# GpSimd waits for the landing of every second group's row gathers in a graph-network kernel

## What was changed

After the four gathers of every second group of a block (q = 1 and q = 3), GpSimd waits until all four of that group's gathers have landed, and adds one to the semaphore `passed`, which nothing waits for. This happens in all three passes, 104 times in each. No gather, buffer or other wait is changed.

```diff
                         for j in range(S4):
                             nc.gpsimd.indirect_dma_start(
                                 G[:, q, j, 0:w], None, table,
                                 bass.IndirectOffsetOnAxis(STAGE[:, u, q * S4 + j:q * S4 + j + 1], 0))\
                                 .then_inc(s["gath"][q], 16)
+                        if q % 2:
+                            wait(pool, s, "gath", (b + 1) * 16 * S4, q)
+                            gated(pool, passed)
```

## The computation

```python
# layer 0 (pass "diff")
h = features @ W_neigh.T + b_neigh
h_src = h[src]
edge_feats = jnp.abs(h[dst] - h_src)
seg_sum = jax.ops.segment_sum(concat([h_src, edge_feats]) @ W_edge.T + b_edge, dst, n)
# layer 1, twice (passes "att0" and "att1")
att = jnp.einsum('ehd,ehd->eh', q[dst], k[src]) / scale
ex = jnp.exp(clip(att, -50, 50) - m[dst])
msg = (v[src] * alpha[:, :, None]).reshape(-1, D)
aggr = jax.ops.segment_sum(msg, dst, num_segments=n)
# layers 2 and 3: convolutions, here products with a dense adjacency matrix
agg = jax.ops.segment_sum(h[src], dst, num_segments=n)
...
```

## Where the time went without the edit

| what | value |
|---|---|
| median of 3 runs | 8543.87 us (8541.23 to 8553.88) |
| the profiled execution | 8526.94 us, span 8525.1 us |
| PE busy | 6242.3 us (73%) |
| DVE busy | 4874.3 us (57%) |
| ACT busy | 3171.5 us (37%) |
| POOL busy | 2490.9 us (29%) |
| gathers, first pass | 832, from 1615.9 to 3020.2 us |
| gathers, second and third pass | 1664, from 3367.0 to 6770.6 us |

### Its profile

How to read it: one execution, slowest core, us unless ns; L and a number is a source line. 1 busy time by engine, 2 the same in 40 slices (tenths; PEclk the granted TensorE clock), 3 DMA queues, 4 the chain that set the end, 5 groups by cost and what they waited for, 6 DMA issues and landing times. The chain is left out here.

```text
span 8525.1 us, 132579 instructions
## 1 busy us (share of the span) xinstructions
PE 6242.3 (73%) x30617; PEld 4121.2 (48%) x30618; DVE 4874.3 (57%) x14510; ACT 3171.5 (37%) x6201; POOL 2490.9 (29%) x2518
## 2 busy tenths in 40 slices
PE   7997998577777765666666665566656579999988
PEld 3443444365555654444444454444444454444433
DVE  9999888666666656666666646666666540100000
ACT  2552554255555532444444442444444330000000
POOL 0000000266555611555555501555555400000000
PEclk9999999789888886777777786777777789999999
DMA  0000000144444431555454501444444517777799
GB/s 15 0 0 0 0 0 15 61 139 136 135 134 135 137 64 58 162 158 158 159 160 158 154 26 60 145 146 147 146 144 148 136 40 290 291 272 287 286 378 390
DMA packets 445521, 1166.23 MB, mean 137 GB/s; under 512 B 93566, under 2 KB 156606, under 8 KB 413148
## 3 DMA queue, kind: packets, MB, share of 16 engines
q1 hardware_dynamic: 336652, 891.04, 28.1%
q0 software_dynamic: 106496, 272.79, 12.8%
q10 hardware_dynamic: 2256, 0.89, 0.0%
HBM read 759.01 MB, written 404.15 MB: 136 GB/s over the span
## 5 line engine op out<-in xcount | busy, mean ns | idle before, releaser
L666 POOL DMA_INDIRECT ACC<-tab_kv,STAGE x1664 | 1623.7, 976 | 2126.7 <-DVE SCR L1732 753.1
L1187 ACT ACTIVATE PS<-PS,X 128x512 f32<-128x512 f32 x1456 | 967.6, 665 | 1429.2 <-remote 821.1
L872 PE MATMUL PS<-ITEM 128*128 128x512 f16 x1456 | 672.4, 462 | 848.3 <-ACT PS L1187 669.3
L733 PE MATMUL PS<-Q 128*128 128x416 f16 x6464 | 1174.5, 340 | 93.1 <-DVE Q L1475 93.1
L1679 DVE TENSOR_TENSOR ACC<-ACC,PS 128x137 f32 (+1 forms) x2288 | 749.1, 327 | 797.4 <-remote 387.8
L860 PE MATMUL PS<-SCR 128*128 128x137 f32 x3328 | 679.3, 363 | 560.3 <-DVE ACC L1679 428.9
L666 POOL DMA_INDIRECT SCR<-tab_h,STAGE x832 | 846.8, 1018 | 621.1 <-PE PS L864 273.3
L860 PEld LDWEIGHTS PS<-SCR 128*128 128x128 f32 x3328 | 572.3, 250 | 737.8 <-DVE ACC L1679 557.3
L733 PEld LDWEIGHTS PS<-Q 128*128 128x128 f16 x6464 | 611.4, 98 | 656.1 <-issue 197.1
L842 PE MATMUL PS<-Q,SCR 128*128 x4992 | 837.5, 321 | 82.8 <-issue 69.5
L1028 PE MATMUL PS<-ACC,Q 128*128 128x512 f32 (+3 forms) x2548 | 845.3, 578 | 59.5 <-DMA ACC<-adj 58.7
(11 more groups left out here) (291 smaller groups left out, 8004.7 us busy)
## 6 DMA issues: line engine op xcount, KB each, us to landing
ACC<-adj SPq DMA_DIRECT2D x252, 1792.0 KB, 6.8
adj<-X SPq DMA_DIRECT2D x936, 256.0 KB
adj<-ITEM SPq DMA_DIRECT2D x520, 256.0 KB
ACC<-tab_kv,STAGE POOLq DMA_INDIRECT x1664
SCR<-tab_h,STAGE POOLq DMA_INDIRECT x832
tab_kv<-SCR SPq DMA_DIRECT2D x14, 896.0 KB, 4.1
ACC<-adj SPq DMA_DIRECT2D x21, 448.0 KB, 4.1
tab_h<-SCR SPq DMA_DIRECT2D x7, 448.0 KB, 3.0
```

Of the source, the lines that this page charges most:

```text
L666: nc.gpsimd.indirect_dma_start(G[:, q, j, 0:w], None, table, bass.IndirectOffsetOnAxis(STAGE[:, u, q * S4 + j:q * S4 + j + 1], 0))\
L733: ins = nc.tensor.matmul(SUMS[:, at:at + w], OHP[:, u, k, :], OHS[:, u, q * w:(q + 1) * w], start=first and u == 0, stop=last and u == RIN ...
L872: nc.tensor.matmul(CLASS_SUM[k % 2], OHS1[:, k % ring, :], OHD[:, k % ring, :], start=False, stop=True, skip_group_check=True).then_inc(ad ...
L1187: nc.scalar.activation(CLASS_SUM[(k + 1) % 2], CLASS_SUM[k % 2], ACT.Copy, scale=KEEP[:, bass.ds(i, 1)])\
```

## A guess before measuring

The prediction took the round of TensorE, ScalarE and VectorE, not the gathers, to bound the edge passes. 8544 us plus 0 to 6 us for later third groups at pass starts gave 8547 us, range 8528 to 8585.

## Measured

Slower: a run takes 0.52% more time than it did.

The kernel became slower by 0.5%: 8593.37 us against 8551.83 us, each the median of eight runs, ratio 1.0052 (95% interval 1.0041 to 1.0063). The forecast was no change, 8547 us, with a range up to 8585.

What follows compares the result with a forecast made beforehand.

Steps and rivals of the forecast that it cites:

- the round of the three engines sets the period, not the gathers: Edge passes: the round of TensorE, ScalarE and VectorE sets a group's period; VectorE waited for a gather only twice, 12.2 us.
- sum of 0 to 6 us: Whole kernel: nothing leaves the path; the third group's 2 us delay at a pass start costs up to 2 us three times.
- Where GpSimd starts late, the rows are not yet wanted: Edge passes: four gathers and the landing take 7 us, which leaves over 10 us of slack before the rows are used.
- The size of the wait: GpSimd, 104 added waits per pass: each landing wait lasts 1.9 us, perhaps 3 us beside the stores.
- its cover by idle time: GpSimd: the idle time of two groups, 4.2 to 4.6 us, covers the wait; it falls behind a microsecond or two at most.
- the one forecast for the starts of the passes: Start of each pass: the third group comes 2 us later, which costs up to 2 us three times.
- The strongest case against: Edge passes: 6 us landings beside adjacency stores make gathers the bound, 312 pairs times 2 us, about 9170 us; slower overall 0.23.
- a shifted rhythm of the engines: Whole kernel: a changed rhythm of the engines could move the time by 0.3% either way; no chance of its own given.

## Looking back

### Why the prediction was wrong

**The main cause.** The kernel became 0.5% slower because the waits moved GpSimd's bursts of gathers to a worse place in the first pass. While a burst (the four gathers of a group, 5.0 us) runs, the completions of TensorE's products reach the other engines late, and a wait for a landing makes the next burst begin later in the round of the engines. In the first pass the bursts after such a wait began 1.67 us ahead of the products that make a group's sums instead of 3.08 us (means from the ninth group on). The time from the first of these products to VectorE's addition that needs them grew from 3.45 to 3.89 us, and with it the round of a group from 6.81 to 7.22 us: 84.8 us in the 207 rounds of the pass. With the wait in the first pass alone the kernel took 1.0084 of the time before, in the other two alone 0.9967, in all three 1.0052. With as many waits at the same places, each for a landing long past, it took 0.9991: it is the stop that does it and not the instructions.

**The gain in the later passes is explained only in part.** The third pass became 27.8 us shorter. The second took 1553.4 us, within the 1542.8 to 1559.5 us that it took in five kernels without waits in it. In both the waits cut the mean delay of the sums' completion (from 1.78 to 1.00 us and from 2.33 to 1.06 us). That fits the gain of the third and not the second, so what else decides it stays open.

**The step that failed: "the round of the three engines sets the period, not the gathers".** The prediction took from VectorE's two waits for a gather in the later passes (there was a third, of 6.3 us, in the first pass) that gathers touch the round only through their rows, so a shift of the bursts was worth nothing in its sum of 0 to 6 us. With the first pass's gathers left out, that pass fell from 1410 to 1107 us and the kernel to 0.9645 of its time. So the gathers set 22% of that pass, and hardly any of it stood in a line that names them. The change itself added 84.8 us there, where the sum had up to 2 us for each pass.

**"Where GpSimd starts late, the rows are not yet wanted".** True but for the first groups of a pass, and beside the point. In the first pass of the changed kernel every burst after the first four ended at least 6.1 us before its rows were used. With the first pass's bursts put off to after VectorE's additions, with no wait for a landing at all, the rows were early too (after the first four groups, by 7.5 us at least), and the kernel took 1.0198 of its time. Slack in the data does not say that the place of a transfer is free.

**The size of the wait.** Forecast as 1.9 to 3 us; the landings came 1.6 us after the fourth gather's end in the first pass and 2.1 and 1.8 us in the others (medians), and GpSimd's mean idle time after the groups with a wait went from 1.44 to 2.83 us in the first pass. This term was about right, and its cover by idle time too; that VectorE was held by gathers for 30.6 us instead of 18.5 us is a small cost near the one forecast for the starts of the passes. The Trainium skill, "Perfetto Trace Analysis", section "DMA Instruction — SWDGE (GPSIMD)", says that the profiled end of such a DMA is the end of descriptor generation and not of the data movement. The trace agrees: the landings lie 1.6 to 2.1 us behind the recorded ends.

**The strongest case against.** It had the right sign for the wrong reason: landings of 6 us and passes bound by the gathers, at about 9170 us. Landings took about 2 us. The last rival, "a shifted rhythm of the engines", with 0.3% either way, was the one nearest to what happened: the first pass lost by it and the third, as far as is known, won. It had no cause named and was too small; the measured 8593.37 us lie 8.4 us above the range's end of 8585 us.

**What the profile before already showed.** In the first pass VectorE sat idle for 2.18 us ahead of an addition at 2426.03 us whose products were all recorded as ended at 2424.26 us, and the releaser was given as "remote", which means that no instruction in the profile ended when the wait did. A wait that ends a microsecond after its releaser's record, or has none, tells of a delay that no instruction's line holds. Followed there, it could have led to the bursts.

**The clock.** TensorE's granted clock was at its lower level (1.2 GHz) for 314 us of the first pass before and for 406 us after. It belongs to the effect, since it was at its upper level throughout the pass without gathers, and it probably makes it larger. It is not needed for it: among the sums made wholly at the upper level (2.4 GHz), about half of the groups, the time from first product to addition also grew, from 3.45 to 3.88 us. How much of the 84.8 us is its share was not measured.

**What stays open.** How the gathers make TensorE's completions late. The profile models the ends of matmuls, so it cannot tell whether the products themselves finish late or only the word of it comes late. Nor was it separated whether the making of the descriptors, their hand-over to the DMA engines or the moving of the rows does it. With the gathers replaced by six fills of numbers (iotas) per group on GpSimd, 698.7 us of work that wrote the same buffers, the pass took 1106.6 us, as with GpSimd idle, so it is no matter of GpSimd working beside TensorE. The Trainium skill, "SBUF — State Buffer", section "SBUF: two separate sides", says that compute engines and DMAs do not contend at the on-chip memory, that within the engines only the port pair shared by VectorE and GpSimd does, and that TensorE waits for nobody there. The 1106.6 us with iotas agree with the part on GpSimd. The delay of TensorE's completions with gathers in flight, 0.89 us against 0.01 us without, exists all the same; whether it arises at that memory or elsewhere no run here shows.

### What to carry to other kernels

Before calling an engine off the critical path because nobody waits for its data, leave its work out once: here gathers whose rows were nearly always early cost 22% of a pass. When a consumer starts well after the record of what released it ended, look for what else was in flight at that time, and lay those starts beside it. Pacing transfers by a wait is a shift of their phase against the other engines, so its sign can differ from stage to stage; try it one stage at a time. Here waits in the two later passes alone made the kernel 0.33% faster, and the same waits in the first pass alone made it 0.84% slower.

### What the runs showed of the hardware

- In the first pass, with bursts of four gathers (5.0 us) on GpSimd, TensorE's completions were seen until about 2.5 us after a burst's beginning; from 3.0 to 5.5 us, in which the kernel before has 248 recorded ends, none was seen, and 354 came between 5.5 and 6.5 us. With the bursts moved by the change, 49 of 386 were seen in that stretch, so the hold is not absolute. ScalarE's and VectorE's completions, where the trace has their times, came 0.01 us after their records in the median.
- Beside gathers the trace lacks times of semaphores: in the first pass before, 159 of the 208 completions of VectorE's one-hot operations have one; without gathers all 208 do. A missing time is no sign of a late completion.
- The hold spans several instructions of TensorE: in one case of the kernel before, the last product of the sums, a 128x512 item and four transposes, recorded as ended at 2410.73, 2410.94 and 2411.38 us, raised their semaphores at 2412.46, 2412.50 and 2412.55 us.
- The granted clock of the first pass was 0.89 with gathers and 1.00 without, with the same matmuls in it. TensorE's recorded work was 1002.5 us with gathers and 864.7 us without, and the round 6.81 and 5.35 us.
